# A new order of the instructions on TensorE, VectorE, ScalarE and GpSimd in a fused feed-forward, attention, feed-forward block

## The diff under test

The four texts of `ORDER` are written anew. The stages, their instructions, their semaphores and the loads are the same; only the place of a stage in its engine's queue differs. The order was found by a search that delayed stages at random, over eight sets of times at which the loads land. The diff:

```diff
--- before.py
+++ after.py
@@ -63,50 +63,49 @@
 ORDER = {
     "tensor": """
         fill.0.6 fill.0.8 fill.0.13 fill.0.15 fill.0.24 fill.0.2 fill.0.18 fill.0.19 fill.0.11 turn_x_f.0.0
-        fill.0.25 turn_x_f.1.0 route_f.0.0 route_f.1.0 base_f.0.0 base_f.1.0 center.0.0 turn_h_f.0.0
-        turn_h_f.1.0 lora_f.0.0 lora_f.1.0 absorb.0.0 turn_x_q.0.0 absorb.1.0 turn_x_q.1.0 qkv.0.0 qkv.1.0
+        fill.0.25 turn_x_f.1.0 route_f.0.0 route_f.1.0 base_f.0.0 center.0.0 turn_h_f.0.0 base_f.1.0
+        turn_h_f.1.0 lora_f.0.0 lora_f.1.0 turn_x_q.0.0 absorb.0.0 absorb.1.0 turn_x_q.1.0 qkv.0.0 qkv.1.0
         latents.0.0 center.0.1 latents.1.0 absorb.0.1 absorb.1.1 chunk.0.0 absorb.0.2 absorb.1.2 keys.0.0
-        chunk.1.0 absorb.0.3 absorb.1.3 turn_q.0.0 chunk.0.1 scores.0.0 turn_q.1.0 chunk.0.2 keys.1.0 wvo.0.0
+        chunk.1.0 absorb.0.3 absorb.1.3 keys.1.0 turn_q.0.0 chunk.0.1 scores.0.0 turn_q.1.0 chunk.0.2 wvo.0.0
         turn_q.0.1 chunk.0.3 scores.0.1 turn_q.0.2 chunk.1.1 wvo.0.1 scores.0.2 turn_q.0.3 chunk.1.2 scores.0.3
-        turn_q.1.1 turn_p.0.0 scores.1.0 scores.1.1 chunk.1.3 turn_p.0.1 scores.1.2 scores.1.3 turn_q.1.2
-        turn_p.0.2 values.0.0 wvo.0.2 values.0.1 wvo.0.3 turn_p.0.3 scores.1.4 scores.1.5 turn_q.1.3 turn_p.1.0
+        turn_p.0.0 turn_q.1.1 chunk.1.3 scores.1.0 scores.1.1 turn_q.1.2 turn_p.0.1 scores.1.2 scores.1.3
+        turn_p.0.2 wvo.0.2 values.0.0 values.0.1 wvo.0.3 turn_p.0.3 scores.1.4 scores.1.5 turn_p.1.0 turn_q.1.3
         values.0.2 values.0.3 turn_p.1.1 project.0.0 turn_p.1.2 scores.1.6 scores.1.7 turn_p.1.3 values.1.0
         values.1.1 values.1.2 turn_p.1.4 project.0.1 turn_p.1.5 values.1.3 values.1.4 values.1.5 turn_p.1.6
         project.1.0 turn_p.1.7 project.1.1 values.1.6 values.1.7 turn_x_b.0.0 project.1.2 project.1.3
-        route_b.0.0 turn_x_b.1.0 route_b.1.0 base_b.1.0 mid.0.0 turn_h_b.0.0 base_b.0.0 keep.0.0 turn_h_b.1.0
-        lora_b.0.0 keep.0.3 lora_b.1.0 keep.0.1
+        route_b.0.0 turn_x_b.1.0 keep.0.0 keep.0.3 route_b.1.0 base_b.1.0 turn_h_b.0.0 keep.0.1 mid.0.0
+        base_b.0.0 turn_h_b.1.0 lora_b.0.0 lora_b.1.0
     """,
     "scalar": """
         turn_x_f.0.0 turn_x_f.1.0 gate_f.0.0 gate_f.1.0 turn_h_f.0.0 turn_h_f.1.0 turn_x_q.0.0 turn_x_q.1.0
-        absorb.0.0 rotary_w.0.0 rotary_w.0.1 rotary_w.0.2 latents.0.0 squares.0.0 latents.1.0 squares.1.0
-        chunk.0.0 absorb.0.1 absorb.0.2 keys.0.0 rotary_w.0.3 chunk.1.0 absorb.0.3 turn_q.0.0 chunk.0.1
-        turn_q.1.0 chunk.0.2 keys.1.0 wvo.0.0 turn_q.0.1 chunk.0.3 exps.0.0 turn_q.0.2 chunk.1.1 exps.0.1
-        turn_q.0.3 exps.0.2 chunk.1.2 turn_q.1.1 turn_p.0.0 exps.0.3 wvo.0.1 chunk.1.3 turn_p.0.1 exps.1.0
-        turn_q.1.2 turn_p.0.2 exps.1.1 wvo.0.2 wvo.0.3 o.0.0 turn_p.0.3 exps.1.2 turn_q.1.3 turn_p.1.0 exps.1.3
-        turn_p.1.1 o.0.1 turn_p.1.2 exps.1.4 exps.1.5 turn_p.1.3 exps.1.6 turn_p.1.4 exps.1.7 turn_p.1.5 o.1.0
-        turn_p.1.6 o.1.1 turn_p.1.7 o.1.2 o.1.3 turn_x_b.0.0 gate_b.0.0 turn_x_b.1.0 gate_b.1.0 turn_h_b.0.0
-        mid.0.0
+        absorb.0.0 rotary_w.0.0 squares.0.0 latents.0.0 rotary_w.0.1 latents.1.0 rotary_w.0.2 squares.1.0
+        absorb.0.1 chunk.0.0 rotary_w.0.3 absorb.0.2 keys.0.0 chunk.1.0 absorb.0.3 keys.1.0 turn_q.0.0 chunk.0.1
+        turn_q.1.0 chunk.0.2 wvo.0.0 turn_q.0.1 chunk.0.3 exps.0.0 turn_q.0.2 chunk.1.1 exps.0.1 turn_q.0.3
+        wvo.0.1 chunk.1.2 exps.0.2 turn_q.1.1 turn_p.0.0 chunk.1.3 exps.0.3 turn_p.0.1 exps.1.0 turn_p.0.2
+        turn_q.1.2 exps.1.1 wvo.0.2 o.0.0 wvo.0.3 turn_p.0.3 exps.1.2 turn_p.1.0 exps.1.3 turn_q.1.3 turn_p.1.1
+        exps.1.4 o.0.1 turn_p.1.2 exps.1.5 turn_p.1.3 exps.1.6 turn_p.1.4 exps.1.7 turn_p.1.5 o.1.0 turn_p.1.6
+        o.1.1 turn_p.1.7 o.1.2 o.1.3 turn_x_b.0.0 gate_b.0.0 turn_x_b.1.0 gate_b.1.0 turn_h_b.0.0 mid.0.0
     """,
     "vector": """
-        norm_f.0.0 norm_f.0.1 norm_f.1.0 norm_f.1.1 shift_f.0.0 shift_f.1.0 gate_f.0.0 gate_f.0.1 gate_f.0.2
+        norm_f.0.0 norm_f.0.1 norm_f.1.0 shift_f.0.0 norm_f.1.1 shift_f.1.0 gate_f.0.0 gate_f.0.1 gate_f.0.2
         gate_f.1.0 gate_f.0.3 gate_f.1.1 gate_f.0.4 gate_f.0.5 gate_f.1.2 gate_f.0.6 gate_f.1.3 gate_f.1.4
-        gate_f.1.5 gate_f.1.6 center.0.0 add_f.0.0 norm_q.0.0 add_f.1.0 norm_q.0.1 gains.0.0 norm_q.1.0
-        norm_q.1.1 absorb.0.0 raw.0.0 raw.1.0 latents.0.0 center.0.1 key_rotary.0.0 keys.0.0 latents.1.0
-        rotate.0.0 absorb.0.1 absorb.0.2 key_rotary.1.0 keys.1.0 rotate.1.0 absorb.0.3 rotate.0.1 keys_low.0.0
-        turn_q.1.0 scores.0.0 rotate.0.2 keys_low.1.0 rotate.0.3 scores.0.1 rotate.1.1 invert.0.0 wvo.0.0
-        scores.0.2 scale_p.0.0 invert.0.1 scores.0.3 scale_p.0.1 invert.0.2 scores.1.0 turn_q.1.1 scores.1.1
-        rotate.1.2 scale_p.0.2 invert.0.3 scale_p.0.3 scores.1.2 wvo.0.1 invert.1.0 scale_p.1.0 scores.1.3
-        turn_q.1.2 rotate.1.3 wvo.0.2 o.0.0 invert.1.1 scale_p.1.1 scores.1.4 wvo.0.3 turn_q.1.3 invert.1.2
-        scale_p.1.2 scores.1.5 invert.1.3 scale_p.1.3 o.0.1 scores.1.6 invert.1.4 scores.1.7 scale_p.1.4
-        invert.1.5 scale_p.1.5 invert.1.6 add_p.0.0 scale_p.1.6 invert.1.7 scale_p.1.7 o.1.0 norm_b.0.0 o.1.1
-        o.1.2 norm_b.0.1 o.1.3 add_p.1.0 norm_b.1.0 gate_b.0.0 norm_b.1.1 gate_b.0.1 gate_b.0.2 gate_b.0.3
-        gate_b.0.4 gate_b.0.5 gate_b.0.6 gate_b.1.0 gate_b.1.1 gate_b.1.2 gate_b.1.3 gate_b.1.4 gate_b.1.5
-        base_add.0.0 gate_mid.0.0 gate_b.1.6 add_b.0.0 add_b.1.0
+        gate_f.1.5 gate_f.1.6 center.0.0 add_f.0.0 add_f.1.0 norm_q.0.0 norm_q.0.1 norm_q.1.0 norm_q.1.1 raw.0.0
+        absorb.0.0 gains.0.0 raw.1.0 key_rotary.0.0 latents.0.0 keys.0.0 center.0.1 latents.1.0 key_rotary.1.0
+        rotate.0.0 absorb.0.1 keys.1.0 keys_low.0.0 absorb.0.2 rotate.1.0 absorb.0.3 keys_low.1.0 rotate.0.1
+        turn_q.1.0 rotate.0.2 scores.0.0 scores.0.1 rotate.0.3 wvo.0.0 invert.0.0 rotate.1.1 scale_p.0.0
+        invert.0.1 scores.0.2 wvo.0.1 scores.0.3 rotate.1.2 scale_p.0.1 invert.0.2 turn_q.1.1 scores.1.0
+        scores.1.1 scale_p.0.2 invert.0.3 scale_p.0.3 scores.1.2 rotate.1.3 scores.1.3 turn_q.1.2 invert.1.0
+        scale_p.1.0 o.0.0 invert.1.1 wvo.0.2 scale_p.1.1 wvo.0.3 scores.1.4 invert.1.2 scale_p.1.2 turn_q.1.3
+        scores.1.5 invert.1.3 scale_p.1.3 o.0.1 invert.1.4 scale_p.1.4 scores.1.6 invert.1.5 scale_p.1.5
+        scores.1.7 invert.1.6 scale_p.1.6 invert.1.7 add_p.0.0 norm_b.0.0 scale_p.1.7 o.1.0 o.1.1 norm_b.0.1
+        o.1.2 o.1.3 add_p.1.0 norm_b.1.0 gate_b.0.0 gate_b.0.1 norm_b.1.1 gate_b.0.2 gate_b.0.3 gate_b.0.4
+        gate_b.0.5 gate_b.0.6 gate_b.1.0 gate_b.1.1 gate_b.1.2 gate_b.1.3 gate_b.1.4 gate_b.1.5 base_add.0.0
+        gate_mid.0.0 gate_b.1.6 add_b.0.0 add_b.1.0
     """,
     "gpsimd": """
-        norm_f.0.0 norm_f.1.0 pair.0.0 norm_q.0.0 norm_q.1.0 rotary_w.0.0 rotary_w.0.1 rms.0.0 rotary_w.0.2 rms.1.0
-        rotate.0.0 rotate.1.0 rotary_w.0.3 rotate.0.1 rotate.0.2 rotate.0.3 rotate.1.1 rotate.1.2 rotate.1.3
-        norm_b.0.0 norm_b.1.0
+        norm_f.0.0 norm_f.1.0 pair.0.0 norm_q.0.0 norm_q.1.0 rotary_w.0.0 rms.0.0 rotary_w.0.1 rotary_w.0.2
+        rms.1.0 rotate.0.0 rotate.1.0 rotary_w.0.3 rotate.0.1 rotate.0.2 rotate.0.3 rotate.1.1 rotate.1.2
+        rotate.1.3 norm_b.0.0 norm_b.1.0
     """,
 }
```

## What the kernel has to compute

```python
x = x + 0.5 * ffn(layernorm(x))
x = x + attn(layernorm(x))
x = x + 0.5 * ffn(layernorm(x))

def ffn(x):                      # 256 -> 256, LoRA of rank 64, gated per row
    logits = repeat(sigmoid(x @ router_W.T), 2) + biases      # 64 a row
    sparse = top 8 of logits, the others 0
    gating = sparse / sum(sparse) * 8
    return x @ base_W.T + 2.0 * ((x @ A.T) * gating) @ B.T

def attn(h):                     # latent attention, 16 heads
    q = rmsnorm(h @ w_qa.T, g_qa) @ w_qb.T       # 192 wide, then 16 x (128 + 64)
    ckv = h @ w_kva.T                            # 64 latent + 64 rotary
    kv = rmsnorm(ckv[:, :64], g_kva) @ w_kvb.T   # 16 x (128 key + 128 value)
    # rotary on q's and the shared key's last 64, causal softmax over 256 keys
    return softmax(mask(query @ key.T * scale)) @ v @ w_o.T
```

## The kernel as it stood

| | |
|---|---|
| time, median of 2 runs | 79.13 us (78.95 to 79.3) |
| profiled execution, its own time | 79.43 us |
| its span on the slowest core, core 4 | 77.6 us |
| spans of the 8 cores | 75.7 to 77.6 us |
| mean granted TensorE clock | 0.978 on core 4, 0.997 to 1.000 on the others |
| busy on core 4: PE, DVE, ACT, POOL | 70.9, 54.7, 47.0, 27.6 us |
| PE idle that the waits name, core 4 | 4.1 us in six waits, the longest 1.1 us |

### Profiler output for the unedited kernel

How to read it: one execution, slowest core, us unless ns; L and a number is a source line. 1 busy time by engine, 2 the same in 40 slices (tenths; PEclk the granted TensorE clock), 3 DMA queues, 4 the chain that set the end, 5 groups by cost and what they waited for, 6 DMA issues and landing times.

```text
span 77.6 us, 1860 instructions; the slowest of 8 cores (75.7 to 77.6 us)
## 1 busy us (share of the span) xinstructions
PE 70.9 (91%) x610; PEld 59.9 (77%) x610; DVE 54.7 (71%) x229; ACT 47.0 (61%) x141; POOL 27.6 (36%) x53
## 2 busy tenths in 40 slices
PE   4965998999999799999999999999999999997970
PEld 4954985685877797795999887798999999877950
DVE  0080595737899919936979999999999393178980
ACT  6103202069959554879889999699599854533200
POOL 5045004088999597555614082030000000055000
PEclk9999579999999999999999999999999999999999
DMA  0969999999999500000000000000000000000004
GB/s 12 235 116 258 263 317 334 274 298 360 357 334 325 220 13 0 8 4 0 0 4 0 0 0 8 0 0 4 0 0 8 0 0 0 0 0 8 0 0 135
DMA packets 2793, 7.56 MB, mean 97 GB/s; under 512 B 544, under 2 KB 1376, under 8 KB 2400
## 3 DMA queue, kind: packets, MB, share of 16 engines
q1 hardware_dynamic: 2560, 7.31, 30.8%
q10 hardware_dynamic: 224, 0.13, 0.9%
HBM read 7.18 MB, written 0.26 MB: 96 GB/s over the span
## 4 chain that ended last, share of the span: by engine, by line
PE 85%; DMA 7%; issue 2%; SPq 1%; ACT 1%; DVE 1%
PE bank L834 16%; PE bank L980 12%; PE bank L1010 12%; PE bank L1041 8%; DMA fw<-in_ffn_w 7%; PE bank L946 6%; PE bank L865 6%; PE bank L1056 5%; PE bank L961 5%; PE bank L853 4%; PE bank L918 3%; PE bank L1059 2%; PE bank L895 2%; PE bank L841 1%; SPq L301 1%
## 5 line engine op out<-in xcount | busy, mean ns | idle before, releaser
L478 ACT ACTIVATE qb_nope<-qb_nope,low 128x128 f32<-128x128 f32 (+1 forms) x32 | 14.3, 453 | 0.3 <-DVE low L743 0.3
L743 DVE CUSTOM_DVE_ANT_0 qb_nope<-bank,consts 128x128 f32<-128x128 f32 (+1 forms) x32 | 9.8, 351 | 0.5 <-issue 0.5
L372 POOL TENSOR_TENSOR qnat<-qr 128x256 f32<-128x256 f32 x8 | 6.2, 777 | 7.7 <-DVE qr L732 7.6
L487 ACT COPY probT<-bank 128x512 f32<-128x512 f32 x12 | 7.0, 587 | 2.9 <-PE bank L834 2.9
L368 POOL TENSOR_TENSOR qr<-qnat,consts 128x256 f32<-128x256 f32 x8 | 6.8, 850 | 5.6 <-ACT qnat L461 5.6
L758 DVE TENSOR_TENSOR qb_nope<-qb_nope,inv 128x512 f32<-128x512 f32 x12 | 8.6, 717 | 0.2
L834 PE MATMUL bank<-consts,qb_nope 128*128 128x128 f32 x48 | 7.4, 277 | 0.0
L461 ACT ACTIVATE qnat<-bank,rms 128x512 f32<-128x512 f32 x8 | 5.5, 686 | 2.8 <-PE bank L980 2.8
L980 PE MATMUL bank<-wq_hi,qlT 128*128 128x512 f32 x16 | 6.9, 434 | 0.0
L339 POOL TENSOR_SCALAR b_var<-b_mv 128x1 f32<-128x1 f32 x2 | 0.4, 219 | 17.7 <-DVE b_mv L570 17.7
L1041 PE MATMUL bank<-probT,kc 128*64 128x128 f32 x96 | 6.5, 278 | 0.0
(11 more groups left out here) (161 smaller groups left out, 186.9 us busy)
## 6 DMA issues: line engine op xcount, KB each, us to landing
wo_t<-in_wo_t SPq DMA_DIRECT2D x2, 1024.0 KB, 18.8
rotary_raw<-in_rotary SPq DMA_DIRECT2D x1, 1024.0 KB, 11.0
qb_nope<-in_qb_nope SPq DMA_DIRECT2D x2, 384.0 KB, 9.6
qb_nope<-in_qb_nope SPq DMA_DIRECT2D x1, 768.0 KB, 13.5
wk_raw<-in_wk SPq DMA_DIRECT2D x1, 512.0 KB, 8.6
wv_raw<-in_wv SPq DMA_DIRECT2D x1, 512.0 KB, 14.7
qkv_wt<-in_qkv_w SPq DMA_DIRECT2D x1, 320.0 KB, 6.4
x_sb<-in_x SPq DMA_DIRECT2D x1, 256.0 KB, 3.1
```

Of the source, the lines that this page charges most:

```text
L372: nc.gpsimd.tensor_tensor(qnat[:, n % QBUF, :, KL:KD], qr1[:, n % 2], qr2[:, n % 2], ALU.add).then_inc(rot_ready, 1)
L478: last = nc.scalar.activation(prob[:, n % BUF, part], neg[:, n % BUF, part], ACT.Exp, scale=-1.0, bias=low[:, t, h:h + 1], accum_out=den[: ...
L487: nc.scalar.copy(probT[:, n % BUF, :], probT_ps[:]).then_inc(probT_ready, 1)
L743: last = nc.vector.tensor_tensor_reduce(neg[:, n % BUF, part], score_ps[n % 2][:, part], mask[:, S - width:S], 1.0, BIG, ALU.add, ALU.min, ...
```

## Measured

The kernel now needs 0.52% more time.

| | before | new order |
|---|---|---|
| median of all runs | 79.25 us (37 runs) | 79.79 us (38 runs) |
| ratio to before | | 1.0052, 95% interval 1.0026 to 1.0079 |
| profiled execution, its own time | 79.43 us | 79.81 us |
| its span on the slowest core | 77.6 us (core 4) | 77.8 us (core 6) |
| spans of the 8 cores | 75.7 to 77.6 us | 75.4 to 77.8 us |

The new order is slower by half a per cent, about 0.4 us. The forecast was 78.8 us and a small gain.

What follows compares the result with a forecast made beforehand. The prediction took TensorE to bound the kernel, so only its idle time could be saved: 79.1 - 0.4 (head) - 0.1 (middle hole) + 0.3 (late first chunk) - 0.1 (tail) gives 78.8 us, range 78.0 to 79.6.

Steps and rivals of the forecast that it cites:

- VectorE's order delays the first chunk by about 0.3 us: Middle: squares and key_rotary now precede latents, so the first chunk of queries may wait about 0.3 us.
- the sum: Whole kernel: 79.1 - 0.4 - 0.1 + 0.3 - 0.1 gives 78.8 us.
- the head gains 0.4 us, which is passed on: Head: base_f of tile 1 fills TensorE's 0.51 us hole; net about 0.4 us gained, passed on through TensorE work.
- keys.1.0 fills the hole of 0.51 us, for 0.1 us: Middle: keys.1.0 fills TensorE's one 0.51 us hole, but its input is ready only at about 26.0 us; 0.1 us gained.
- from 28 us on nothing is to be had: From 28 us on: no gain possible; a bad place could only cost.
- the tail gains 0.1 us at most: Tail: base_b of tile 0 and unread matmuls move, but VectorE's last 2 us keep their order; 0.1 us at most.

Runs made afterwards that it cites:

- gq late: Kernel before with gains.0.0 moved between raw.0.0 and raw.1.0, all else as before: ratio 1.0028 to the kernel before, median 79.64 us (10 runs).
- new order again: The new order unchanged, run again beside other kernels on the first chip: median 79.3 us (12 runs), ratio 1.0008 to the kernel before.
- gq early: New order with gains.0.0 put back behind norm_q.0.1 on VectorE: median 79.28 us (12 runs), ratio 0.9973 to the kernel before.

## Looking back

### Why the prediction was wrong, and where its steps held

**The cause.** The new order is slower because VectorE's gq, a tensor_scalar of two columns that scales the gains of the queries' norm, was moved from a place where GpSimd is idle to one where GpSimd usually subtracts two SBUF tensors for 1.27 us. It then lasts until that subtraction ends: 0.66 to 1.25 us on seven of the eight cores against 0.14 us before. The copy of raw (qkv's result, taken out of PSUM) for tile 1 stands behind it, TensorE waits for that copy, and everything behind is TensorE's. The way from the first qkv matmul to the absorb behind the latents grew from 3.49 to 3.96 us in the mean of the cores. With gq alone put back to its old place, the mean of the eight core spans fell from 76.33 to 75.76 us, where the kernel before had 76.01 on the same chip. With GpSimd's subtraction moved out of the way and gq left where it was, gq took 0.16 us on all eight cores and the one run took 78.23 us. With gq at its old place and TensorE's tail as before, the rest of the new order unchanged, the kernel took 0.9931 of the time before (interval 0.9890 to 0.9973), where the whole change took 1.0052 (1.0026 to 1.0079).

The Trainium skill states in "SBUF — State Buffer", section "Who interferes with whom", that VectorE and GpSimd share one pair of SBUF ports as an exclusive lock, that a tensor_scalar may enter a mode that takes it, and that the second to issue is blocked until the first is done. The trace agrees: on core 1 gq begins at 17.05, 0.05 us behind GpSimd's subtraction (17.00, 1.27 us long), and ends at 18.30, 0.03 us behind it; on core 0, where gq came at 16.12, ahead of the subtraction at 16.50, it took 0.16 us. Which mode gq ran in is not seen in any run here.

**The step that VectorE's order delays the first chunk by about 0.3 us.** This was the failed step. The prediction saw that the stretch behind qkv could lose, but put the loss on the latents, which now come behind squares on ScalarE and behind key_rotary on VectorE, and let them hold back the first chunk. The first chunk started right behind absorb, as before. The loss sat one step earlier, at raw of tile 1, which gq held up. From the first qkv matmul to the first score matmul the change costs 12.47 - 11.86 = 0.61 us, of which 0.11 us is a turn that was only moved there. That leaves 0.50 us lost where the sum had 0.3 lost and 0.1 gained. The word gains.0.0, which issues gq, stands in the diff between the two raw and has no term in the sum; by its 0.13 us before it looked free there.

**The step that the head gains 0.4 us, which is passed on.** The sign held, the size did not. The hole before the second turn of h, 0.51 us on core 7, is gone, and the first qkv matmul came 0.66 us earlier in the mean (15.28 to 14.62). Part of that is core 4 of before, whose granted clock was 0.74 from 5 to 10 us, a stretch partly at the lower of its two levels; without core 4 on both sides it is 0.52 us. Much of the rest is when the loads landed in that one execution: in a second kernel with the old head (the kernel before with gq late, whose VectorE has 0.13 us less to do there) the first qkv matmul came at 14.86 us in the mean, and in the six executions with the new head at 14.42 to 14.90. TensorE's idle time from its first matmul on qkv_wt (center.0.0, with the wait before it) to the first qkv matmul was 0.49 and 0.42 us with the old head and 0.21 to 0.33 with the new one, so that an estimate from these rows gives the order about 0.2 us: the new order meets the load of qkv_wt sooner and waits up to 0.8 us for it on single cores. "Passed on" was too simple: where gq was put back, TensorE reached an absorb before its part of qb_nope had landed, by 0.17 us or more on six of eight cores.

**The step that keys.1.0 fills the hole of 0.51 us, for 0.1 us.** It did not. The hole behind the last absorb stayed at the same place in the queue, up to 1.12 us with turn_q.0.0 behind it (before) and up to 0.95 us with keys.1.0 (the new order). The chain calls it "issue" and names nobody, and that should have warned against counting on it.

**The step that from 28 us on nothing is to be had.** It was wrong by about 0.2 us. From the first score matmul to the last projection matmul it went from 40.47 to 40.13 us; 0.11 us of it is the moved turn. The rest is a wait of TensorE for GpSimd's rotation ahead of one group of turns. The chain on core 4 before has it as 1.09 us for eight matmuls, the same count that elsewhere takes 0.87, and the timeline, in the last row below, names the 0.22 us:

```profile
40.59 0.87 PE bank L834 x8
...
45.95 1.09 PE bank L834 x8
```

```profile
45.95 0.42 PEld L834 LDWEIGHTS bank<-consts,qnat 128*128 128x128 f32 x4 [0.22 <-POOL qnat L372]
```

In the new order this group (turn_q.1.2) stands ahead of two scores that it stood behind, but VectorE's and GpSimd's share of the rotation comes earlier still: on core 6 GpSimd ends at 43.43 us, 0.73 us before the turns start, and the eight matmuls take 0.87 us. The prediction read no idle time from a chain that is TensorE from end to end. A chain shows a short wait only as a longer piece.

**The step that the tail gains 0.1 us at most.** It lost 0.11 us, 6.50 to 6.61 us on every core. The additions do stand in the same order, but ahead of them TensorE reaches the turn of h for tile 1 later. In both orders it stands behind the four matmuls of base_b of tile 0; in the new one mid and an unread keep were put between the turn of h for tile 0 and base_b, which starts 0.4 us later. With TensorE's old tail in the new order it was 6.50 us again.

**The sum.** Taken from one profiled execution of each kernel, in the mean of the cores, the head gives -0.66, qkv to scores +0.61, the middle -0.34 and the tail +0.11, together -0.3 us. The timed runs say otherwise. On the chip where both ran side by side the mean of the eight core spans was 76.01 us before and 76.33 us in the new order (76.24 and 76.33 with every run counted): in the mean, too, the new order gained nothing. The profiled execution of before had 76.79 us, at the top end of the 75.84 to 76.79 of its 35 runs, and its head was late. With the 0.2 us estimated above for the head the parts give -0.2 + 0.61 - 0.34 + 0.11 = +0.2 us. With gq and the tail put back they give -0.2 + 0.03 - 0.34 = -0.5 us, and the runs measured 75.59 against 76.12.

The time is that of the slowest core. Between the slowest of before (core 4) and of after (core 6) the head gave -0.88, qkv to scores +1.24 (11.64 to 12.88), the middle -0.33 and the tail +0.11, together +0.14 us up to the last addition: on core 6 gq took 1.14 us and the nameless hole 0.79. Why the slowest core lost more than the mean is open. When the change itself was run again on another occasion, its ratio was 1.0008 (0.9968 to 1.0049), so the size of the slowdown is known only to within a few tenths of a per cent. That gq's place costs time is shown by its trace and by the core spans; that the tail costs 0.11 us is shown by the trace alone; and the two together are what stands between the new order and the 0.9931.

One thing is not settled. The hole behind the last absorb was 0.58 to 0.76 us in the mean of the cores in the three executions of the new order in which gq was held, and 0.19 to 0.33 us in the three in which it was not; yet in the kernel before it fell from 0.62 to 0.40 us when gq was moved late. How much of the gain from putting gq back comes through this hole was not tested.

### What to carry to other kernels

When an order changes, read each moved VectorE operation beside what GpSimd does at its new place, however short its row is; a two-column operation cost TensorE up to 0.85 us here. In a queue that works in order, put what the next stage waits for ahead of such small work, or run the small work where the other engine is idle. And do not read a few tenths of a microsecond in the head off one profiled execution: its loads may have landed late, as they did here. The mean of the core spans over many runs told these kernels apart where the time of the slowest core did not.

### What the runs showed of the hardware

VectorE's small tensor_scalar, held by GpSimd's work, is the main finding; core 1 of the new order shows it with the longest wait:

```profile
17.00 1.27 POOL L360 TENSOR_TENSOR wq_lo<-rotary_raw,wq_hi 128x512 fp32r<-128x512 f32 x1 [0.82 <-ACT wq_hi L447]
17.05 1.25 DVE L549 TENSOR_SCALAR gq<-gains 128x2 f32<-128x2 f32 x1
18.21 0.28 DVE L660 COPY raw<-bank 128x128 f32<-128x128 f32 x1
...
18.74 0.44 PE L833 MATMUL bank<-consts,raw 128*128 128x128 f32 x2 [0.85 <-DVE raw L661]
```

The second is the hole that both orders have behind the last absorb, from 0 to 1.5 us long and named "issue". It goes with one packet on the queue of instructions. Six cores, with that packet bracketed in windows of 0.25 us:

| kernel, core | packet first seen in the window from | hole |
|---|---|---|
| before, core 1 | 21.75 | none |
| before, core 0 | 23.00 | 24.87 to 25.37 |
| new order again, core 2 | 22.00 | none |
| new order again, core 0 | 23.75 | 25.11 to 26.17 |
| gq late in before, core 1 | 24.25 | 26.45 to 26.69 |
| gq early, core 3 | 21.00 | none |

The view of the loads on core 0 before, from 23.00 to 23.25 us (packets, MB, share of 16 engines), has it beside the weights:

```profile
q1 hardware_dynamic: 9, 0.07, 62.9%
q8 instruction: 1, 0.02, 23.7%
```

23.7% of 16 engines' 0.25 us is 0.95 us for this packet. In the 64 core traces of the eight profiled kernels the packet comes once between 21 and 25 us. 51 of them have a hole of 0.1 us or more, and in each it ends 1.1 to 1.6 us behind the packet's end. In the 13 without one, TensorE's next matmul starts 1.0 to 2.5 us behind the packet's end. That TensorE waits there for its own instructions, which queue behind the bulk of the loads, fits all of this, but was only argued: no run changed the loads or the count of instructions. The Trainium skill, in "Runtime: NRT & Kernel Launch", section "Instruction fetch mechanics", says that instructions are fetched in blocks of 16 KiB by a DMA queue of their own and that the cost is mostly hidden. The 0.02 MB of the packet fits the block. If the hole is that fetch, it was not hidden here: it cost up to 1.5 us, on a core of the new order with its old tail.
